# Behind a sequential scan: one group of products moved from GpSimd to VectorE, a rotation moved behind a normalisation, and unread matmuls redistributed on TensorE

## What was changed

The last two heads' values of the third tile are combined by VectorE right behind the scan instead of GpSimd. `rotate(0, 0, 0)` moves on VectorE from the front of the last tile's path to a place behind `x2n`. The 12 unread matmuls ahead of the transposition of `x2n` become 5; 14 are put ahead of the first transposition of queries and keys, 18 ahead of the first slot and 16 into the second slot.

```diff
--- before.py
+++ after.py
@@ -251,7 +251,7 @@
 
         names = """loaded loaded_late loaded_last x_loaded consts
             known_v_mm known_v_exp known_gated known_var known_x1 known_x2 known_x2_mm known_xt known_xt_split
-            known_logits known_gate gates_held largest_found searched known_unit_mm known_unit known_values
+            known_logits known_gate gates_held largest_found searched known_unit_mm known_unit known_values last_values
             var rstd dve_own pool_own
             f_ready f_transposed fT_ready q_mm q_ready signs_ready q_padded prev_mm prev_ready v0_mm v0_ready
             max_ready e_ready c_ready c_kept col_mm col_ready vT_mm v_moved base_mm base_ready further_mm further_ready tok_mm tok_ready v_tok_ready v_stored
@@ -574,7 +574,7 @@
                         without_first(t)
                     elif j == 3:
                         known_gates(t)
-                    elif j > UNITS_FROM:
+                    elif j > UNITS_FROM and m + 1 < TILES:
                         known_values(t, 2 * (j - UNITS_FROM - 1) + 1)
 
             rstd(LN_F)
@@ -1092,14 +1092,26 @@
 
             dve.wait_ge(s["loaded_late"], 16 * len(LATE))
             done(nc.vector.tensor_tensor(x1n[:, KNOWN, :], xs[:, KNOWN, :], attn_b, ALU.add))
-            dve.wait_ge(s["col_ready"], STEPS)
-            rotate(0, 0, 0)
+
+            def last_known_values(t, d):
+
+                dve.wait_ge(s["known_unit"], 4 * pairs_of_units(t, d))
+                dve.wait_ge(s["known_values"], pairs_of_units(t, d) - 1)
+                two = v_units[:, value_slots(t, d), :]
+                by_expert = two.rearrange("p h (e r) -> p (h e) r", e=E)
+                g = gv[:, t, 2 * d * E:(2 * d + 2) * E].unsqueeze(2).to_broadcast([P, 2 * E, PD])
+                done(nc.vector.tensor_tensor(by_expert, by_expert, g, ALU.mult))
+                for half_of in (E // 2 * PD, E // 4 * PD):
+                    done(nc.vector.tensor_tensor(two[:, :, 0:half_of], two[:, :, 0:half_of], two[:, :, half_of:2 * half_of], ALU.add))
+                nc.vector.tensor_tensor(v_all[:, 2 * d:2 * d + 2, t, :], two[:, :, 0:PD], two[:, :, PD:2 * PD], ALU.add)\
+                    .then_inc(s["last_values"], 1)
+
+            last_known_values(KNOWN - 1, H // 2 - 1)
             dve.wait_ge(s["last_exp"], 3)
             e_last = gated[:, KNOWN, :]
             done(nc.vector.tensor_tensor(e_last, e_last, fs[:, KNOWN, :], ALU.mult))
             moments(gated[:], LAST, EPS / 4)
 
-            dve.wait_ge(s["known_values"], KNOWN * H // 2)
             weighted(gated, attn_g, LAST)
             done(scaled(LN_ATTN, lambda t: x1n[:, t, :], x1n, LAST))
 
@@ -1247,6 +1259,8 @@
 
             moments(x1n[:], LAST)
             centred(x1n[:], LN_X1, x2n[:], LAST).then_inc(s["x2_ready"], 1)
+            dve.wait_ge(s["col_ready"], STEPS)
+            rotate(0, 0, 0)
             dve.wait_ge(s["xhi_ready"], 1)
             nc.vector.tensor_tensor(XTlo[:, LAST_TOKENS], XTn[:, LAST_TOKENS], XThi[:, LAST_TOKENS].bitcast(F32),
                                     ALU.subtract).then_inc(s["xlo_ready"], 1)
@@ -1626,6 +1640,8 @@
                         nc.tensor.matmul(bank[t % 2][:], sq[:, head, q], sk[:, head, :],
                                          start=False, stop=True).then_inc(s["s_mm"], 1)
                     i = t - WEIGHTS_AFTER
+                    if first and i == 0:
+                        keep_clock(16)
                     if i < UNITS and (not first or i >= 0):
                         pe.wait_ge(s["s_exp"], base + i + 1)
                         if not first or i >= 1:
@@ -1683,11 +1699,11 @@
                         last.then_inc(s["f_mm"], 1)
 
 
-            pe.wait_ge(s["known_values"], KNOWN * H // 2)
+            pe.wait_ge(s["last_values"], 1)
             pe.wait_ge(s["kh_cleared"], 1)
             project(bank[6][:, 0:256], 0, KNOWN - 1)
             zero_outputs()
-            keep_clock(12)
+            keep_clock(5)
             pe.wait_ge(s["x2_ready"], 1)
             nc.tensor.transpose(bank[3][:, 0:P], x2n[:, KNOWN, :], ident[:]).then_inc(s["x2_transposed"], 1)
             keep_clock(2)
@@ -1696,9 +1712,11 @@
             nc.tensor.matmul(bank[5][:, 0:G * E], XTn[:, LAST_TOKENS], wsel[:], start=True, stop=True).then_inc(s["logits"], 1)
             pe.wait_ge(s["xlo_ready"], 1)
             project(bank[6][:, 256:512], 0, KNOWN).then_inc(s["qk_mm"], 1)
+            keep_clock(14)
             transpose_head(0, 0)
             transpose_head(0, 1)
             values(0)
+            keep_clock(18)
             for hp in range(PAIRS):
                 ending = hp == PAIRS - 1
                 slots(0, hp, 0, UNITS + (HEAD_SLOTS if ending else 0), hp == 0, {}, (0, hp + 1), ending=ending)
```

## The program it belongs to

```python
def step(buf, q_i):                                  # 448 times, one after the other
    ki = concatenate([buf, zeros((B, 1, D))], axis=1)
    alpha = softmax(einsum('bwd,d->bw', q_i[:, None, :] * ki, w2_w) + w2_b[0], axis=1)
    v_i = einsum('bwd,bw->bd', ki, alpha)
    return concatenate([buf[:, 1:, :], v_i[:, None, :]], axis=1), v_i
...
y = tanh(v_local) * feature + feature
return _layer_norm(y, ln_g, ln_b)
...
q = _rope(einsum('bsd,hdp->bhsp', x, Wq))
k = _rope(einsum('bsd,hdp->bhsp', x, Wk))
gv = _gate(x, Wsel_v)                                # sigmoid, kept for the 2 largest of 8 experts
v = einsum('bsd,bhse,hedp->bhsp', x, gv, Wv)
att = softmax(einsum('bhsp,bhtp->bhst', q, k) / sqrt(P), axis=-1)
o = einsum('bhst,bhtp->bhsp', att, v)
go = _gate(x, Wsel_o)
src2 = einsum('bhsp,bhse,hepd->bsd', o, go, Wo)
src = _ln(src + src2, ln1_g, ln1_b)
src = _ln(src + relu(src @ W1 + b1) @ W2 + b2, ln2_g, ln2_b)
...
x = x + attn(_layernorm(x));  x = x + ffn(_layernorm(x))
```

## The kernel as it stood

| | |
|---|---|
| time, median of 3 (lowest to highest) | 714.85 us (714.36 to 714.86) |
| span of the profiled execution, slowest core | 712.8 us (cores 710.6 to 712.9) |
| busy: PE, DVE, ACT, POOL | 84%, 91%, 72%, 44% |
| end of the scan's last step on DVE | 453.7 us |
| last known values on POOL | 453.8 to 458.5 us |
| DVE busy 455 to 458.5, 467 to 477 us | 3.39 of 3.5 us, 9.48 of 10 us |
| granted clock, 458.5 to 467 us; 467 to 469; 469 to 477; 477 to 479; behind | 1.00; 0.79; 0.50; 0.65; 1.00 |
| PE idle ahead of: first transposition of queries and keys; first scores (L1625); first transposition of probabilities | 1.90; 1.41; 1.23 us |
| transposition of `x2n`, gate logits: start on PE | 463.61, 464.38 us |
| chain of waits, by engine | DVE 55%, PE 37%, POOL 3% |

### Its profile

The page is one execution under the profiler, slowest core; times in us unless marked ns, Lnnn a source line. Parts: engine busy times, 40 slices in busy tenths (PEclk is TensorE's granted clock), DMA queues, the critical chain, the costliest instruction groups (busy, mean ns, idle before and its releaser), DMA issues.

```text
span 712.8 us, 18188 instructions; the slowest of 8 cores (710.6 to 712.9 us)
## 1 busy us (share of the span) xinstructions
PE 596.5 (84%) x3997; PEld 477.9 (67%) x3997; DVE 645.4 (91%) x5456; ACT 516.2 (72%) x2194; POOL 311.5 (44%) x590
## 2 busy tenths in 40 slices
PE   4466657899986789997679999779999999999996
PEld 2344445666654566665456666658999999999986
DVE  2799999999999999999999999789888888888866
ACT  2788888788887888888778888446576676675742
POOL 1454453667664266666426666425304214215001
PEclk9999999999999999999999999979999999999998
DMA  4122217000000000000000000000000000000000
GB/s 108 32 75 75 61 30 252 1 3 2 1 2 1 3 1 2 2 2 2 2 0 2 2 2 2 1 1 1 2 1 1 2 1 1 1 2 2 1 2 16
DMA packets 5819, 12.53 MB, mean 18 GB/s; under 512 B 976, under 2 KB 2640, under 8 KB 5584
## 3 DMA queue, kind: packets, MB, share of 16 engines
q1 hardware_dynamic: 5712, 11.37, 5.8%
HBM read 11.10 MB, written 0.26 MB: 16 GB/s over the span
## 4 chain that ended last, share of the span: by engine, by line
DVE 55%; PE 37%; POOL 3%; issue 2%; ACT 2%; DMA 1%; POOLq 0%; DVEq 0%; ACTq 0%
DVE terms L1009 10%; PE bank L1279 9%; DVE terms L976 9%; DVE bank L986 8%; PE bank L1585 8%; DVE k_scores L1001 7%; PE bank L1612 6%; DVE terms L989 6%; DVE terms L996 5%; DVE coeffs L1014 4%; PE bank L1625 2%; PE bank L1626 2%; PE bank L1392 2%; PE bank L1539 2%; PE bank L1443 2%
## 5 line engine op out<-in xcount | busy, mean ns | idle before, releaser
L1372 PE MATMUL bank<-base_scores,raw 32*32 32x31 f32 (+15 forms) x896 | 131.2, 230 | 85.0 <-DVE raw L996 69.4
L1372 PEld LDWEIGHTS bank<-base_scores,raw 32*32 32x32 f32 x896 | 79.2, 135 | 157.8 <-DVE raw L996 141.3
L714 ACT ACTIVATE bank<-k_scores,shift 32x32 f32<-32x32 f32 x448 | 140.0, 313 | 53.2 <-DVE k_scores L1001 38.9
L723 ACT ACTIVATE k_scores<-bank,coeffs 32x31 f32<-32x31 f32 (+1 forms) x448 | 121.4, 271 | 16.2 <-PE bank L1372 5.9
L1009 DVE CUSTOM_DVE_ANT_0 terms<-k_scores,bank 32x32 f32<-32x32 f32 x446 | 113.5, 254 | 1.6 <-ACT k_scores L723 0.4
L1001 DVE SCALAR_TENSOR_TENSOR k_scores<-bank,score,shift 32x1 f32<-32x1 f32 x447 | 91.0, 204 | 0.0
L976 DVE CUSTOM_DVE_ANT_0 terms<-k_scores,bank 32x32 f32<-32x32 f32 x447 | 88.7, 198 | 0.0
L989 DVE CUSTOM_DVE_ANT_0 terms<-k_scores,bank 32x32 f32<-32x32 f32 x447 | 80.2, 179 | 0.0
L450 POOL TENSOR_TENSOR vm<-vm 128x256 f32<-128x256 f32 (+1 forms) x32 | 19.1, 597 | 132.3 <-DVE vm L1112 131.0
L996 DVE CUSTOM_DVE_ANT_0 terms<-coeffs,bank 32x32 f32<-32x32 f32 x448 | 76.3, 170 | 0.0
L865 ACT COPY pT<-bank 128x512 f32<-128x512 f32 x64 | 37.4, 585 | 53.6 <-PE bank L1279 53.3
(11 more groups left out here) (254 smaller groups left out, 1729.1 us busy)
## 6 DMA issues: line engine op xcount, KB each, us to landing
wraw<-in_wsplit SPq DMA_DIRECT2D x21, 256.0 KB, 2.8
wo<-in_wo SPq DMA_DIRECT2D x1, 4096.0 KB, 17.3
rows<-in_rows SPq DMA_DIRECT2D x1, 320.0 KB, 4.9
xs<-in_x SPq DMA_DIRECT2D x1, 256.0 KB, 3.6
w<-in_w SPq DMA_DIRECT2D x1, 256.0 KB, 5.8
out<-probs SPq DMA_DIRECT2D x2, 128.0 KB, 1.8
attn_rows<-in_attn_rows SPq DMA_DIRECT2D x1, 128.0 KB, 4.6
wsel<-in_wsel SPq DMA_DIRECT2D x1, 128.0 KB, 4.7
```

Source lines behind the costliest of these rows:

```text
L714: nc.scalar.activation(by_slot(e_row[n % 2]), row(m, u), ACT.Exp, bias=shift[:, n % 2:n % 2 + 1], scale=-1.0, accum_out=z_row[n % 2]).then ...
L723: nc.scalar.activation(key_block(m)[:, u, after(u):], column_bank[:, 0:ROWS - after(u)], ACT.Identity, scale=coeffs[:, m % 2, 1, c:c + 1]) ...
L1372: nc.tensor.matmul(column_bank[:, 0:ROWS - after(u)], raw[:, n % 4, 0:1].to_broadcast([KEYS, KEYS]), base_scores[:, m % 2, after(u):ROWS], ...
```

## A guess before measuring

Behind the scan the kernel was taken as bound by a short serial stretch, then TensorE. Logits 2.4 us earlier, less 0.8 us back, with little from the clock, gave 1.6 us: 713.2 us, range 712.1 to 714.9.

## On the chip

The kernel needs nearly the same time, 0.31% less.

| | before | after |
|---|---|---|
| time, median (lowest to highest), 6 runs each on one chip | 714.45 us (713.47 to 714.86) | 712.37 us (712.10 to 712.62) |
| ratio, with 95% interval | | 0.9969 (0.9959 to 0.9979) |
| span of the profiled execution, slowest core | 712.8 us | 710.3 us |
| cores | 710.6 to 712.9 us | 709.6 to 710.3 us |

The kernel became 2.1 us faster, 0.31%. The slowest core (core 7 in both profiles) ended its scan 0.39 us sooner in the profile after than in the one before, and no code of the scan was changed, so spans alone mislead at this size.

A forecast was written before the change was run, and what follows sets the result against it.

The forecast's parts named there:

- The path to `x2n`: Behind the scan: last values about 2.6 us on VectorE, product with `fs` about 0.3 us, `x2n` ready near 460.7.
- The rotation in the way of the logits: After `x2n`: gate logits need the rotation's reads, 1.28 us, so they start near 462.0, 2.4 us earlier.
- The 7 unread matmuls that were dropped: Ahead of `x2n`'s transposition, 1.9 us late: TensorE, started 2.0 us earlier with 7 fewer, would wait for `x2n`.
- The loss by the later unread matmuls: 14, 18 and 16 in gaps of 1.9, 1.4 and 1.2 us: 0.8 us back if TensorE starts them at half speed.
- The clock: Granted clock of 0.50 at 469 to 471 should be higher, bringing little because VectorE sets the pace.
- The case for slower: Lower clock through the 14 and 18, first scores over 3 us later than possible, 715.6 us; chance of slower 0.13.

## Review

### Why the direction came out as forecast, and where the sum was off

**Main cause.** The gate logits of the last tile start 1.9 us sooner behind the scan (8.37 us instead of 10.26, mean of the eight cores, and 2.35 on the core that was last before), and everything behind them is a chain that passes nearly all of this on to the end. They start sooner because the last values, combined by VectorE, no longer hold back `x2n` (1.0 us sooner) and TensorE's start (1.8 us sooner), and because the rotation no longer stands on the way to `x2n`. In time: 2.1 us, 714.45 to 712.37 us, ratio 0.9969 (0.9959 to 0.9979). With only the order of work changed and the unread matmuls left as they were, 12 ahead of the transposition of `x2n` and none later, the kernel took 712.76 us, ratio 0.9970 (0.9958 to 0.9981), and from the scan's end to the last instruction 256.72 us, against 256.81 with everything changed and 258.77 before. So the order made the gain, and the counts of unread matmuls added nothing to it that either number shows. (Each ratio here and below is to the kernel before on the same chip; the chips differ by up to 0.7 us.)

**The path to `x2n`: right, with its sizes.** It was said that the last values would take 2.6 us on VectorE, that the product with `fs` would then start at once and take 0.3 us instead of 0.81, and that `x2n` would be ready 1.0 us sooner. The values took 2.74 us, the product 0.29, and the operation that writes `x2n` moved by 1.02 us (its start from 7.72 to 6.70 us behind the scan's end, mean of the cores). Why the product had taken 0.81 us, and the sum that ends the rotation 1.42 us instead of 0.41, the chain of waits of the kernel before shows (start us, length us, what):

```profile
455.82 1.28 POOL v_units L450
457.10 0.07 issue
457.17 0.80 POOL v_units L450
457.96 0.07 issue
```

And VectorE's two operations beside them (timeline before, same core):

```profile
455.95 1.42 DVE L1091 TENSOR_TENSOR qk_sb<-qk_sb,rot 128x256 f32<-128x256 f32 x1
...
457.30 0.81 DVE L1099 TENSOR_TENSOR gated<-gated,fs 128x128 f32<-128x128 f32 x1
```

The sum began at 455.95 and ended at 457.37, 0.27 us behind the end of GpSimd's operation beside it (457.10); the product, begun at 457.30, ended at 458.11, 0.15 us behind the end of GpSimd's next one (457.96). On the other seven cores the two distances are the same within 0.02 us. Each had two operands in SBUF; the rotation's first product, with one operand in PSUM, took 0.42 us beside a busy GpSimd and 0.42 beside an idle one. So of the rotation's five operations only the last was slow. The Trainium skill, "SBUF — State Buffer", section "Who interferes with whom", says that a VectorE instruction with two SBUF inputs contends with a GpSimd instruction that reads SBUF, over a pair of ports that is "an exclusive lock". The trace agrees: VectorE was held until GpSimd's operation had ended, twice on every core. With GpSimd's work gone, the same sum takes 0.41 us.

**The rotation in the way of the logits: right.** It was said that TensorE would wait for `x2n`, that the logits would then wait for the rotation's reads of their bank, and start 2.4 us sooner. On the slowest core they start 8.38 us behind the scan's end instead of 10.73, released by the rotation's last read. The two rows below are from the timeline before and the timeline after; in brackets, where TensorE idled, stand the idle time and who ended it. With the rotation put back ahead of the product with `fs` the logits come 0.84 us later than in the changed kernel, and the time is 713.91 us (ratio 0.9989, 0.9980 to 0.9998); with the values back on GpSimd they come 0.66 us later, and it is 713.34 us (0.9977, 0.9968 to 0.9986). Either half of the reordering alone thus gives up a good part of the gain, and for the second the logits show it, as its interval overlaps with the changed kernel's (0.9969, 0.9959 to 0.9979). With the unread matmuls as changed in all four, the time from the scan's end to the last instruction is 257.74 us with neither half, 257.98 with the values alone, 257.32 with the rotation alone and 256.81 with both: the values on VectorE are worth nothing while the rotation still stands ahead of the product.

```profile
464.38 0.86 PE L1696 MATMUL bank<-wsel,XTn 128*128 128x256 f32 x2
...
461.64 1.19 PE L1712 MATMUL bank<-wsel,XTn 128*128 128x256 f32 x2 [0.37 <-DVE qk_sb L1090]
```

**The 7 unread matmuls that were dropped: counted, but not needed.** It was said that the transposition of `x2n` stood 1.9 us behind its data because 12 unread matmuls were ahead of it, and that TensorE would gain by starting 2.0 us earlier and having 7 less. In the old order 5 instead of 12 is worth something (714.11 us, ratio 0.9990, 0.9981 to 0.9999; 0.8 us from the scan's end on). In the new order it is worth nothing, since TensorE's earlier start already hides the 12 behind the rotation on six cores of eight (on the other two the logits come 0.5 to 0.6 us later). TensorE did start earlier, by 1.8 us from the scan's end.

**The loss by the later unread matmuls: mis-sized.** This is the term of the sum that was wrong in size and in place. It was said that 14, 18 and 16 unread matmuls in gaps of 1.9, 1.4 and 1.2 us would give 0.8 us back if TensorE ran at half speed for the first of them. On four cores the 14 did run slowly (2.6 to 2.9 us, 1.8 on the other four) and still gave next to nothing back. From the hold of the gates (VectorE's first operation on them) to the first `smax` (its row maximum of the first scores) VectorE takes 7.75 us on average, 7.71 before; VectorE's slack there held on seven cores, and one lost 0.2 us. What was given back instead is 0.2 us on average between logits and hold: on four cores the two matmuls of the logits run at the lower pace, 1.19 us instead of 0.67, and the hold comes 0.5 us later than on the other four. With the 14, 18 and 16 taken out the kernel took 712.90 us (ratio 0.9972, 0.9961 to 0.9983), 17.42 us from the scan's end to `smax` instead of 17.51. On the slowest core the sum was 2.4 less 0.8; the profiles show 2.36 us sooner at the logits, 0.38 lost from there to the first `smax` and 0.20 gained behind it, 2.18 in all. The forecast 1.6 us was therefore short of the measured 2.1. 0.4 us of the distance between the forecast 713.2 and the measured 712.37 is the starting point: 714.85 us was a median of three executions, and six gave 714.45.

**The clock: right that it rises, right that it brings little.** It was said that VectorE sets the pace in the first slots, so that a higher clock there helps little. The granted clock of the slowest core between 469 and 477 us is 1.00 where it was 0.50. Behind the first `smax` the changed kernel needs 239.30 us, without the later unread matmuls 239.45, and before 239.62. Up to 0.3 us of the gain lie there. With the order changed and 12 unread matmuls ahead of the transposition but none later it is 239.37, so taking the later ones out costs 0.07 to 0.15 us. Core by core that goes with how long the granted clock stays at 0.50. On the ten cores of all eight profiles where it stays there until 7.2 to 7.9 us behind the first `smax` (four of them in the kernel before, none in the changed one) the rest is 239.56 to 240.04 us; on the other 54, where it ends sooner (7.0 us at most) or never falls, 239.21 to 239.53. That makes about half of the 0.3; for the other 0.1 to 0.2 us, which the order of work brings, no run here names the cause.

**The case for slower**, 715.6 us with the first scores over 3 us late, needed the lower level all through the 14 and the 18. On none of the eight profiled cores did that happen: the 8 transpositions behind the 14 took 1.03 to 1.10 us on all of them, 1.8 to 2.0 where the unread matmuls were taken out.

### What to carry to other kernels

Where one engine's list holds work that somebody behind it needs late (here a rotation) and work that sets the end (here a normalisation), put the first behind the second, but only until it is itself what the next step waits for; then its place is worth about the difference of the two waits, which can be read from a trace beforehand (0.9 us expected here, 0.84 measured at the logits). Unread matmuls ahead of a real one cost their time in the chain when TensorE starts late (7 of them 1.5 us on the core that was last), and next to nothing when it starts early enough. Those in gaps later on kept the granted clock at 1.00 here, and paid 0.15 us on average at most, behind the point where TensorE leads the chain. For a gain of 0.3%, count stages from a common event (here the scan's end) and over all cores: the scan's end alone lay anywhere from 452.6 to 454.7 us over the cores of these kernels, for reasons ahead of the change.

### What the runs showed of the hardware

- The granted clock of the profile and TensorE's pace did not agree everywhere: on core 7, between 458.5 and 463 us, the rows say 1.00, and unread matmuls of 256 columns start 0.213 us apart (256 columns in 0.213 us, the lower of the two levels, 1.2 GHz); from 465.3 us on, in the changed kernel, they start near 0.12 us apart, the upper level, and the rows say 1.00 as before. The pace has to be read from the matmuls too.
- Two operations of VectorE with both operands in SBUF took 1.42 and 0.81 us beside GpSimd's elementwise work, and 0.41 and 0.29 without it; each ended 0.15 to 0.28 us behind the end of GpSimd's operation, on all eight cores. Left on GpSimd behind a moved rotation, the same values delayed the product once more: it took 0.39 us and ended 0.15 us behind GpSimd's operation.
- The 12 unread matmuls, the same instructions at the same place, took 1.89 us on core 6 of the kernel before, 2.55 on core 0 and 2.91 on core 7. That alone spreads the transposition of `x2n` over 1.0 us between cores; after the change, with `x2n` as the releaser, the spread is 0.01 us.
